# Filler multiplications on TensorE in the norms, token-major products, and two rewritten stages in a twelve-layer kernel

**Profiler page.** The page is one execution under the profiler, slowest core; times in us unless marked ns, Lnnn a source line. Parts: engine busy times, 40 slices in busy tenths (PEclk is TensorE's granted clock), DMA queues, the critical chain, the costliest instruction groups (busy, mean ns, idle before and its releaser), DMA issues. The chain is left out here.

```text
span 1426.2 us, 20482 instructions; the slowest of 8 cores (1407.9 to 1426.2 us)
## 1 busy us (share of the span) xinstructions
PE 1190.0 (83%) x7165; PEld 937.9 (66%) x7165; DVE 962.1 (67%) x1846; ACT 707.2 (50%) x1364; POOL 488.0 (34%) x443
## 2 busy tenths in 40 slices
PE   5887899968878998895589999598777959999866
PEld 2553688735556886674477777476555649999765
DVE  2453788778966887696545545668779756665578
ACT  3204566559965665664223232464556743333254
POOL 0111254102212542273434332246568432221153
PEclk9677899988989999897699999699689969999968
DMA  2102510030045000233000000230312010000030
GB/s 46 40 1 60 179 73 1 1 87 2 2 129 168 1 1 23 76 111 99 1 1 1 1 1 1 89 119 1 121 25 95 1 67 1 1 1 1 1 121 4
DMA packets 35334, 62.54 MB, mean 44 GB/s; under 512 B 7160, under 2 KB 17400, under 8 KB 34976
## 3 DMA queue, kind: packets, MB, share of 16 engines
q1 hardware_dynamic: 35232, 61.24, 14.3%
HBM read 60.93 MB, written 0.29 MB: 43 GB/s over the span
## 5 line engine op out<-in xcount | busy, mean ns | idle before, releaser
L1495 PE MATMUL banks<-moe_a_xn_high,moe_a_w_up_high 128*128 128x512 f32 x256 | 105.5, 412 | 8.2 <-DVE moe_a_combT L577 4.4
L1496 PE MATMUL banks<-moe_a_xn_low,moe_a_w_up_high 128*128 128x512 f32 x256 | 104.2, 407 | 0.0
L1497 PE MATMUL banks<-moe_a_xn_high,moe_a_w_up_low 128*128 128x512 f32 x256 | 103.9, 406 | 0.0
L1110 ACT ACTIVATE moe_b_silu<-banks 128x512 f32<-128x512 f32 x96 | 57.4, 598 | 80.3 <-PE banks L1497 79.8
L1110 ACT ACTIVATE moe_a_silu<-banks 128x512 f32<-128x512 f32 x96 | 57.4, 598 | 78.2 <-PE banks L1497 77.8
L1130 DVE TENSOR_TENSOR moe_b_full<-moe_b_silu,banks 128x512 f32<-128x512 f32 x96 | 65.8, 686 | 40.4 <-ACT moe_b_silu L1110 37.0
L1130 DVE TENSOR_TENSOR moe_a_full<-moe_a_silu,banks 128x512 f32<-128x512 f32 x96 | 65.8, 686 | 39.9 <-ACT moe_a_silu L1110 36.4
L1495 PE MATMUL banks<-moe_a_hidden_high,moe_a_w_down_high 128*128 128x512 f32 x160 | 69.1, 432 | 24.9 <-DVE moe_a_hidden_low L839 17.0
L1134 DVE TENSOR_TENSOR moe_a_hidden_low<-moe_a_full,moe_a_hidden_high 128x512 fp32r<-128x512 f32 x96 | 87.0, 906 | 1.3 <-ACT moe_a_hidden_high L1117 1.3
L1134 DVE TENSOR_TENSOR moe_b_hidden_low<-moe_b_full,moe_b_hidden_high 128x512 fp32r<-128x512 f32 x96 | 86.7, 904 | 1.3 <-ACT moe_b_hidden_high L1117 1.3
L1495 PE MATMUL banks<-moe_b_xn_high,moe_b_w_up_high 128*128 128x512 f32 x192 | 78.9, 411 | 7.0 <-DVE moe_b_combT L577 4.4
(11 more groups left out here) (521 smaller groups left out, 3449.7 us busy)
## 6 DMA issues: line engine op xcount, KB each, us to landing
moe_a_weight<-weights_by_expert SPq DMA_DIRECT2D x24, 512.0 KB, 11.1
moe_b_weight<-weights_by_expert SPq DMA_DIRECT2D x16, 512.0 KB, 9.2
moe_a_raw_up<-in_moe_up SPq DMA_DIRECT2D x2, 1024.0 KB, 10.8
moe_a_raw_down<-in_moe_down SPq DMA_DIRECT2D x2, 1024.0 KB, 13.6
window_slope<-in_win_slope SPq DMA_DIRECT2D x1, 2048.0 KB, 10.8
moe_b_raw_up<-in_moe_up SPq DMA_DIRECT2D x2, 1024.0 KB, 11.1
moe_b_raw_down<-in_moe_down SPq DMA_DIRECT2D x2, 1024.0 KB, 13.8
moe_a_raw_up<-in_moe_up SPq DMA_DIRECT2D x3, 512.0 KB, 6.9
```

Source lines behind the costliest of these rows:

```text
L1110: act.activation(silu[:, k % 2, :], up_slot(k, 0), ACT.Silu).then_inc(silu_done, 1)
L1495: pe.matmul(out, w_high, x_high, start=first, stop=False)
L1496: pe.matmul(out, w_high, x_low, start=False, stop=False)
L1497: return pe.matmul(out, w_low, x_high, start=False, stop=last)
```

**Starting point.**

- time, median of 3 runs: 1425.14 us (1424.6 to 1425.29)
- the profiled execution's own time: 1427.97 us
- its span on the slowest core: 1426.2 us
- spans of the eight cores: 1407.9 to 1426.2 us
- mean granted clock of TensorE: 0.893 (core 6, the slowest)
- TensorE busy: 1190.0 us (83%)
- VectorE busy: 962.1 us (67%)
- ScalarE busy: 707.2 us (50%)
- GpSimd busy: 488.0 us (34%)

**Reference program.**

```python
x = L0_attn_x                                        # (2, 1024, 128)
x = x + 0.5 * _L0_ffn_ref(_layernorm(x), W1, b1, W2, b2)      # relu, hidden 512
x = x + _L0_attn_ref(_layernorm(x), ...)                      # retention, 16 heads of 8, group norm, @ W_o.T
x = x + 0.5 * _L0_ffn_ref(_layernorm(x), W1, b1, W2, b2)
x = x + 0.5 * _L1_ffn_ref(_layernorm(x), ...)                 # 8 gated experts, hidden 512
x = x + _L1_attn_ref(_layernorm(x), ...)                      # window of 128, 16 heads, @ wo.T + bo
x = x + 0.5 * _L1_ffn_ref(_layernorm(x), ...)
x = x + 0.5 * _L2_ffn_ref(_layernorm(x), ...)                 # 8 gated experts, hidden 256
x = x + _L2_attn_ref(_layernorm(x), ...)                      # gated linear attention
x = x + 0.5 * _L2_ffn_ref(_layernorm(x), ...)
x = x + 0.5 * _L3_ffn_ref(_layernorm(x), ...)                 # "choice": experts choose tokens, gelu, hidden 512
x = x + _L3_attn_ref(_layernorm(x), ...)                      # "features", below
x = x + 0.5 * _L3_ffn_ref(_layernorm(x), ...)

# _L3_attn_ref: 16 heads, D = M = 64
def _phi(x, omega):
    proj = jnp.einsum('bhnd,md->bhnm', x, omega)
    norm = 0.5 * jnp.sum(x * x, axis=-1, keepdims=True)
    return jnp.exp(proj - norm) / math.sqrt(M)
phi_q, phi_k = _phi(_heads(x @ wq.T), omega), _phi(_heads(x @ wk.T), omega)
out = phi_q @ cumsum(phi_k^T v);  z = 1 / (phi_q . cumsum(phi_k) + 1e-06)
return (out * z) @ wo.T + bo
```

**Patch.**

1. `keep_busy` multiplies the identity with itself into an unused bank. It is put into the load stage, the norm stages, the feed-forward stage and the group norm, between the waits of TensorE.
2. The output projections of retention and window attention are no longer stages or steps of their own: the norm stage after them multiplies `yT` by `w_out` tile by tile, in the place of turning it. The feed-forward layer multiplies token by token (`hidden` as the weights, `w2` moving), adds to x itself and takes the moments, and the layer behind it uses the short `normalise_stage`.
3. The choice stage is written anew: four chunks of up-products ahead in four banks in place of two, four buffers of `full` in place of two, matrices rounded by ScalarE and their rest taken by GpSimd.
4. The feature attention is written anew: omega is multiplied into the query and key matrices once (`fold_stage`), queries, keys and their arguments are token-major products of rounded parts, the norms come from squares summed by VectorE, and q and k are turned afterwards.
5. Smaller: the gated experts interleave the first splits of matrices and x; the group norm takes its statistics in the chunks before it.

```diff
+def keep_busy(pe, chip, times):
+    for _ in range(times):
+        pe.matmul(chip.psum[:, 7, 3 * P:4 * P], chip.ident[:, :], chip.ident[:, :], start=True, stop=True)

 def norm_stage(...)            # TensorE
             if scale is not None:
                 for t in range(TILES):
-                    turn = nc_t(pe, psum[:, t // 2, t % 2 * P:(t % 2 + 1) * P], chip.yT[:, t * P:(t + 1) * P], chip)
+                    y_ps, yT = pair_of(t // 2)[:, t % 2 * P:(t % 2 + 1) * P], chip.yT[:, t * P:(t + 1) * P]
+                    if attended:
+                        turn = pe.matmul(y_ps, yT, chip.w_out[:, :], start=True, stop=True)
+                    else:
+                        turn = nc_t(pe, y_ps, yT, chip)
                     if t % 2 == 1:
                         turn.then_inc(y_turned, 1)
+            if not attended:
+                keep_busy(pe, chip, 4)
+            pe.wait_ge(moments_done, 1)
+            keep_busy(pe, chip, 3)
             for t in range(TILES):
+                if t % 2 == 0:
+                    pe.wait_ge(affine_ready, t // 2 + 1)
+                    keep_busy(pe, chip, (3, 3, 2, 1)[t // 2])
                 pe.wait_ge(odd_ready if t % 2 else even_ready, t // 2 + 1)
                 ...
+            keep_busy(pe, chip, 3)

 def ffn_stage(...)             # TensorE
-                        mm = pe.matmul(down[:, q, :], w2[:, c, :], hidden[:, c, :], start=(c == 0), stop=(c == NC - 1))
+            def downs(g):
+                for t in range(4 * g, 4 * g + 4):
+                    for c in range(NC):
+                        pe.wait_ge(relu_done, g * NC + c + 1)
+                        mm = pe.matmul(pair_of(t // 2)[:, t % 2 * P:(t % 2 + 1) * P], hidden[:, c, t * P:(t + 1) * P],
+                                       w2[:, c, :], start=(c == 0), stop=(c == NC - 1))
...
+            ups(0)
+            ups(1)
+            downs(0)
+            downs(1)
+            pe.wait_ge(relu_done, GROUPS * NC)
+            keep_busy(pe, chip, 3)

 choice stage                   # TensorE, ScalarE
-                pe.wait_ge(full_done, step * NC + c + 1)          # one chunk of every second bank
+                if k >= AHEAD:                                    # AHEAD = 4
+                    pe.wait_ge(full_done, k - AHEAD + 1)
...
+            for k in range(CHUNKS):
+                if k + AHEAD < CHUNKS:
+                    ups(k + AHEAD)
+                if k % 2 == 0 and k // 2 < ROUNDS:
+                    sum_round(pe, k // 2)
+                down(k)
...
+            for k in range(CHUNKS + 1):
+                if k < CHUNKS:
+                    act.wait_ge(up_done, k + 1)
+                    if k >= HB:                                   # HB = 4; two buffers before
+                        wait_low(act, k - HB)
+                    act.activation(full[:, k % HB, :], up_bank(k), ACT.Gelu).then_inc(full_done, 1)
+                if k >= 1:
+                    round_hidden(k - 1)
+                step = k // NC - 2
+                if k % NC == 0 and 0 <= step < STASHED:
+                    act.wait_ge(down_done, (step + 1) * NC)
+                    act.copy(stash[:, step, :], down_bank(step)).then_inc(put_by, 1)
+                round_weights(k)

+def fold_stage(chip, omega, turned, folded, raw, raw_in, split):
+            for j in range(2):
+                for m in range(BLOCKS):
+                    mm = pe.matmul(product(j)[:, m * P:(m + 1) * P], turned[j][:, m, :], omega[:, :], start=True, stop=True)
+                mm.then_inc(product_done, 1)
...
 def feature_attention(...)     # TensorE
-                for m in range(BLOCKS):                           # BLOCKS = 8; for keys, and for queries
-                    cols = slice(m * P, (m + 1) * P)
-                    mm = pe.matmul(out[:, cols], weights[:, cols], xc[p][:, :], start=True, stop=True)
-                for half in range(2):                             # for key arguments, and for query arguments
-                    cols = slice(half * GROUP, (half + 1) * GROUP)
-                    split_product(pe, arg_ps[:, cols], [part[:, :] for part in omega_parts],
-                                  [flat(part)[:, cols] for part in raw_parts], last=False)
-                    for part, squares in enumerate(square_parts):
-                        mm = pe.matmul(arg_ps[:, cols], half_parts[0][:, :], flat(squares)[:, cols], start=False, stop=(part == 1))
+                project_tokens(pe, q_ps, x_parts[p], split[0]).then_inc(q_done, 1)          # six multiplications
+                project_tokens(pe, q_arg_ps, x_parts[p], folded[0]).then_inc(q_arg_done, 1)
+                project_tokens(pe, k_ps, x_parts[p], split[1]).then_inc(k_done, 1)
+                project_tokens(pe, k_arg_ps, x_parts[p], folded[1]).then_inc(k_arg_done, 1)
+            def turned_queries(n):
+                pe.wait_ge(q_tok_ready, n + 1)
+                pe.wait_ge(z_ready, n + 1)
+                for m in range(BLOCKS):
+                    mm = nc_t(pe, q_turned_ps[:, m * P:(m + 1) * P], q_tok[:, m * P:(m + 1) * P], chip)
+                mm.then_inc(q_turned, 1)

 def group_norm_stage(...)      # TensorE
-            for g in range(GROUPS):
-                pe.wait_ge(normed, g + 1)
-                pe.matmul(psum[:, g, :], w[:, :], y[:, g * GROUP:(g + 1) * GROUP], start=True,
-                          stop=True).then_inc(out_done, 1)
```

More of the change, by code:

```diff
@@ L347, in _, with ups @@
         def _(pe):
-            for pair in range(0, GROUPS // 2):
-                for q in range(2):
-                    g = pair * 2 + q
+            def ups(g):
+                for c in range(NC):
+                    if g > 0:
+                        pe.wait_ge(relu_done, c + 1)
+                    pe.matmul(up[:, c, :], w1[:, c * P:(c + 1) * P], chip.xnT[:, bass.ts(g, GROUP)],
+                              start=True, stop=True).then_inc(up_done, 1)
+            def downs(g):
+                for t in range(4 * g, 4 * g + 4):
@@ L672, in wait_hidden, with matrices_of, rounded_at, low_of @@
             else:
[L673 to L704, removed]
+                eng.wait_ge(low_by_dve, k + 1 - min(k + 1, SHARED) // 2)
+        def matrices_of(e):
+            ups = [] if e == 0 else [(raw_up[:, e, :], [w[:, :] for w in w_up[e % RING]])]
+            return ups + [(raw_down[:, e, :, :], [w[:, :, :] for w in w_down[e % RING]])]
+        def rounded_at(e):
+            return 0 if e == 0 else 2 * e - 1 if e < RING else (e - RING + 1) * EXPERT + AHEAD + 1
+        def low_of(k):
+            return hidden[1][:, k % HB, :], full[:, k % HB, :], hidden[0][:, k % HB, :].bitcast(F32)
         @block.sync
         def _(sp):
-            def load_weight(e):
-                rows = chip.weights_by_expert[e:e + 1, :].to_broadcast([P, T])
-                sp.dma_start(weight[e][:, :], rows).then_inc(weight_loaded[e], 16)
             for buf, array, arrived in ahead[first_loads:]:
@@ L745, in expert @@
-            def expert(pair, p, last):
-                for g in range(GROUPS):
-                    for c in range(NC):
-                        if not (last and g == GROUPS - 1 and c >= NC - 2):
-                            ups(*later(pair, p, g, c, 2))
-                        down_product(pair, p, g, c)
-                        if not early and pair == 0 and p == 0 and g == 0 and c == 1:
-                            route_turn(pe)
-            route_logits(pe)
-            ups(0, 0, 0, 0)
-            ups(0, 0, 0, 1)
@@ new lines, in down @@
+            def down(k):
+                e, g, c = place(k)
+                step = k // NC
+                if k % EXPERT == 0:
+                    pe.wait_ge(w_split, 2 * e + 1)
+                if c == 0 and 2 <= step < STASHED + 2:
+                    pe.wait_ge(put_by, step - 1)
+                elif c == 0 and step >= 2:
+                    pe.wait_ge(scaled_done, step - 1 - STASHED)
+                wait_low(pe, k)
+                split_product(pe, down_bank(step), [w[:, c, :] for w in w_down[e % RING]],
+                              [h[:, k % HB, :] for h in hidden], first=(c == 0), last=(c == NC - 1)).then_inc(down_done, 1)
@@ L769, in _, with round_hidden @@
+            def round_hidden(k):
+                act.wait_ge(full_done, k + 1)
+                if k >= HB:
+                    act.wait_ge(down_done, k - HB + 1)
+                act.copy(hidden[0][:, k % HB, :], full[:, k % HB, :]).then_inc(high_done, 1)
             wait_matrices(act, chip, 0, all_in)
-            for u in range(NU):
-                act.copy(w_up[0][u][0][:, :], raw_up[u][:, 0, :]).then_inc(first_high, 1)
+            act.copy(w_up[0][0][:, :], raw_up[:, 0, :]).then_inc(first_high, 1)
@@ L857, in expert @@
-            def expert(pair, p, last):
-                for g in range(GROUPS):
-                    step = (pair * 2 + p) * GROUPS + g
-                    for c in range(NC):
-                        if not (last and g == GROUPS - 1 and c >= NC - 2):
```

(65 more changed lines are left out.)

876 lines of the change are left out of this document (382 added, 494 removed).

**After the run.** Faster: a run takes 3.4% less time than it did.

| | before | after |
|---|---|---|
| time, median of 4 runs each | 1424.87 us (1423.06 to 1425.29) | 1376.87 us (1374.93 to 1392.34) |
| after / before, with its 95% interval | | 0.9658 (0.9637 to 0.9678) |
| the profiled execution's own time | 1427.97 us | 1377.05 us |
| span of the slowest core | 1426.2 us (core 6) | 1375.3 us (core 3) |
| spans of the eight cores | 1407.9 to 1426.2 us | 1356.6 to 1375.3 us |

The kernel is 48.0 us faster (3.4%). The forecast was 72 us, with a range that holds the measured time.

What follows compares the result with a forecast made beforehand. The prediction took TensorE to bound the feature attention and a chain to bound the choice stage. Choice 27, features 17, outputs 16 and clock 12 us made 72 us less, about 1352 us, range 1318 to 1383 us.

Steps and rivals of the forecast that it cites:

- Outputs and feed-forward: Group norm's projection (4.8 us), window's output stage (about 3.5 us), part of three norms and two feed-forward layers go: together 16 us.
- Choice stage: Four buffers and four banks ahead take most of ScalarE's waits away: about 117 us in place of 143.7, 27 us less.
- Feature stage: Feature attention: cheaper multiplications in each of 8 chunks, 17 us kept after a few new TensorE waits; fold cancels shorter start.
- per-chunk term: Feature attention, per chunk: 9.6 us of products and arguments replaced by 7.2 us of multiplications and transposes, 2.4 us less.
- Fillers: Behind the norms, where TensorE works at 0.50 clock: fillers lift part of these stretches, 12 us less after delays to transposes.
- The way to a slower kernel: Fillers delay transposes 2 us per norm, TensorE idles 5 us per feature chunk: about 1440 us; chance of slower 0.03.

**Why the prediction was right in direction, with a gain half as large again as the measured one.**

The kernel became 48.0 us faster (1376.9 us in place of 1424.9, ratio 0.9658, interval 0.9637 to 0.9678). The forecast was 1352 us, 72 us faster. The main cause of the gain is the two rewritten stages: their layers went from 145.5 to 124.3 us and from 211.1 to 196.3 us, 36 us of about 52 in the traces. With the old choice stage put back alone its layer took 145.8 us again and the kernel 22.8 us longer; with the old feature stage put back alone its layer took 208.3 us and the kernel 15.3 us longer. (These whole-kernel differences, and the 12.9 us below, are against a worked-out reference that is 3 to 4 us too low by the single layers.) The rest comes from the fillers (12.9 us lost when they are left out, 7 to 9 us by the sum of layers) and from the new outputs and feed-forward (5.8 us when they alone are in). For these two parts together the forecast had 28 us; the ten layers outside the rewritten stages are 16 us shorter in the traces.

**Outputs and feed-forward: 16 us forecast, 5.8 us measured. This is the step that failed.** The forecast added up what is removed: 4.8 us for the group norm's projection, 3.5 us for the window's output stage, and about 8 us from three norms and two feed-forward layers. The first two were about right: with this part alone the stretch from the group norm to the next norm went from 10.1 to 10.3 us down to 4.4 to 4.7 us, on every core, and window attention became 4.4 us shorter. (The whole retention layer became 4.0 us shorter, but it scatters by 8 us between cores, with the clock.) The other 8 us did not come; the rest of the kernel became 1 to 4 us longer. In the expert layer behind the feed-forward the norm did become short, but ScalarE then waits for the first expert's matrices, whose loads are issued from 0.85 us after the norm's start, as before. Timeline of the kernel after, where the norm starts at 126.6 us:

```profile
133.10 0.62 ACT L1045 CAST moe_a_w_up_high<-moe_a_raw_up 128x512 fp32r<-128x512 f32 x1 [3.90 <-DMA moe_a_raw_down<-in_moe_down]
...
135.17 0.80 PE L1439 MATMUL banks<-moe_a_xn_high,moe_a_w_up_high 128*128 128x512 f32 x1 [2.55 <-DVE moe_a_xn_low L1101]
...
159.94 0.47 PE L1439 MATMUL banks<-moe_a_xn_high,moe_a_w_up_high 128*128 128x512 f32 x1 [2.61 <-DVE moe_a_combT L627]
```

and of the kernel before, where it starts at 133.0 us:

```profile
140.73 1.14 ACT L1101 CAST moe_a_w_up_high<-moe_a_raw_up 128x512 fp32r<-128x512 f32 x2 [0.27 <-PEq L74]
...
166.70 0.47 PE L1495 MATMUL banks<-moe_a_xn_high,moe_a_w_up_high 128*128 128x512 f32 x1 [2.71 <-DVE moe_a_combT L577]
```

Before, the rounding of the matrices started 7.7 us after the norm with no wait for a transfer; after, 6.5 us, of which 3.9 us are such a wait. The first product begins 2.5 us earlier in its layer (8.6 in place of 11.1 us), but the product that needs the routing results begins at 33.3 us in place of 33.7. Two other chains end last there, the transfers and then VectorE's routing, and the layer takes 155.8 us in place of 155.4. The second feed-forward layer got no shorter either. Before, its two products took four portions of 5.5, 3.6, 3.6 and 3.6 us on the slowest core. With the new order and no fillers they took 9.6 and 7.3 us on one core, 10.7 and 8.7 us on another, and the output product in the norm 3.6 us and more in place of 1.1 to 1.9 us for the turning. The layer takes 28 us in place of 25 until the fillers bring it to 23.8. Most of this is the clock: in one execution of the same code the layer takes 25.9 us on a core with a granted clock of 0.77 and 29.4 us on one with 0.70. About 1 us is the new order itself, because at 0.77 the layer before took 24.9 us.

**Choice stage: 27 us forecast, 20 to 23 us measured.** The mechanism was right: ScalarE's waits for VectorE's rest fell from 20.6 to 8.9 us, and came back to 20.4 us with the old stage. The forecast named the search on VectorE and ScalarE's rounding as limits; VectorE it is. The whole stage from the norm's start, before (core 6) and after (core 3), and two stretches of after, the search among the chunks and the end:

```profile
997.30:1142.90 145.60, 117.95 (x440) 85.59 (x440) 116.38 (x163) 90.89 (x155) 90.12 (x67) 0.87 0.19 59
```
```profile
982.30:1105.90 123.60, 107.67 (x478) 85.85 (x479) 100.47 (x163) 90.60 (x170) 73.11 (x51) 0.96 0.22 70
...
1020.00:1030.00 10.00, 8.69 (x40) 6.99 (x40) 9.62 (x20) 7.32 (x15) 6.81 (x5) 1.00 0.00 0
1030.00:1040.00 10.00, 7.21 (x31) 5.37 (x30) 9.83 (x9) 7.12 (x15) 5.34 (x3) 1.00 0.02 3
...
1080.00:1105.90 25.90, 19.42 (x80) 14.37 (x80) 23.44 (x25) 12.75 (x25) 14.97 (x10) 1.00 0.00 1
```

The columns are length, then busy time (and instructions) of TensorE, its weight loads, VectorE, ScalarE and GpSimd, then the granted clock. In the search VectorE is busy 9.6 and 9.8 of 10 us, at the end 23.4 of 25.9, while TensorE is idle a quarter of that. More buffers cannot help an engine that is full; that VectorE sets the rest of the time is read from these shares, and no run with less work on it tests it. Its work in the stage did fall from 116.4 to 100.5 us with the same number of instructions; a likely reason for part of it is told below. How essential the buffers are was underestimated: the new order with only two of them made the layer 168.4 us, slower than the old stage.

**Feature stage: 17 us forecast, 11 to 15 us measured, by other terms.** The forecast had 2.4 us less per chunk in each of 8 chunks, minus some waits, and nothing at the start, because the fold would give the start back. Measured were 1.5 us per chunk (22.57 to 21.04 us) and 6 us at the start (from the norm's start to the first state products 36.6 us before, 30.6 us after), although the fold takes 8 us of it. Of these 6 us only about 3 are the new stage's: with the old stage put back alone the first state products begin at 33.6 us.

The per-chunk term was too large, and the starts of the multiplications in four steady chunks show where. The full-precision products of queries and keys cost 3.8 us and not 4.5: the forecast divided 18.1 us for 128 records by eight, but the first chunk ran at half clock (3.75 us, then seven times 2.05 us), and records of neighbours overlap. The twenty multiplications of the arguments cost 4.8 us and not 5.1. What came in their place costs 7.0 us and not 7.2. That makes 1.6 us in place of 2.4.

**Fillers: 12 us forecast, 7 to 13 us measured.** The forecast gave no working for its 12 us, so the agreement of the size is partly luck. The mechanism held: the clock behind the norms rose from 0.50 to 1.00 in the third pair's first expert layer, and the norm's own chain did not become longer.

**The way to a slower kernel** was fillers that delay the transposes without raising the clock, and a token-major chain that leaves TensorE idle 5 us per feature chunk. Neither came: TensorE is busy 159.4 of 167.1 us in the steady feature chunks.

**What to carry to other kernels.**

A term of the form "this work is removed" is worth its duration only where nothing else arrives at the same point: before adding it, read in the next stage what arrives second, a transfer issued at a fixed moment or another engine's chain, and keep only the distance to it. A chain that is cut by more buffers gets shorter only down to the busiest engine's work, so add up each engine's busy time in that stretch first; and an issue order that depends on the depth of a ring must not be judged apart from the depth. A mean duration that includes a stretch at half clock overstates what the same work costs in the steady part. And a reference time that is carried over from another chip has to be checked on the layers that the experiment left alone; here it was 3 to 4 us too low, where the differences read from it were 13 to 23 us.

**What the runs showed of the hardware.**

**A VectorE instruction took 2.7 times as long beside GpSimd.** Three lines of the timeline of the kernel after; all tiles are 128x512 of four-byte elements, and both VectorE instructions read two tiles from SBUF:

```profile
1085.15 0.67 DVE L824 TENSOR_TENSOR moe_a_hidden_low<-moe_a_full,moe_a_hidden_high 128x512 fp32r<-128x512 f32 x1
1085.31 1.68 POOL L886 TENSOR_TENSOR y_features<-y_features,moe_a_scaled 128x512 f32<-128x512 f32 x1 [2.44 <-DVE moe_a_scaled L839]
1085.75 1.78 DVE L830 TENSOR_TENSOR moe_a_stash<-moe_a_stash,moe_a_weight 128x512 f32<-128x512 f32 x1
```

The first began before GpSimd's and took 0.67 us. The second began while GpSimd's ran and took 1.78 us; it ended 0.54 us after GpSimd's (1087.53 and 1086.99 us, the latter rough), nearly its own time alone. This repeats through the end of the stage: the same VectorE instruction of L824 takes 0.67 to 0.69 us with no GpSimd instruction beside it, and 1.75 to 1.79 us where it begins 0.33 us after one of L886. Over the whole stage the rest of the hidden values takes 1.03 us in the mean, 1.20 us before:

```profile
L824 DVE TENSOR_TENSOR moe_a_hidden_low<-moe_a_full,moe_a_hidden_high 128x512 fp32r<-128x512 f32 x48 | 48.4, 1028 | 10.2 <-ACT moe_a_hidden_high L796 9.9
```

GpSimd is busy 73.1 us in the stage in place of 90.1, so part of VectorE's 16 us less can be this: 8.0 us of them lie in the 48 instructions of this rest (56.4 and 48.4 us), and 4.2 us in eight instructions of the search on a single column (0.83 and 0.30 us each). No run measured it by itself. The Trainium skill, page "SBUF — State Buffer", section "Who interferes with whom", says that a VectorE instruction with two inputs in SBUF contends with a GpSimd instruction that reads SBUF; the trace agrees (0.67 and 1.78 us).

**Multiplications that nobody reads hold the clock.** In the two stretches of 8 us from the norm's start the granted clock is 1.00 with fillers and 0.50 without. The level 0.50 is 1.2 GHz, and 1.00 is 2.4 GHz. The Trainium skill, page "TensorE: Matmul & The Clock Gate", section "What's actually happening", says that the throttled state is the default and that activity releases it; the trace agrees (0.50 and 1.00). The fillers don't reach everywhere. The third 8 us of the same layer, where TensorE is busy only 4.5 us for want of routing results, are back at 0.69:

```profile
567.50:575.50 8.00, 4.53 (x12) 3.32 (x13) 6.27 (x19) 4.85 (x10) 2.16 (x2) 0.69 0.34 110
```

The retention stage stands at 0.77 from 36 to 102.8 us, busy 58.9 us of 66.8. It is also where the cores of one execution differ most: between 36 and 95 us core 1 was granted 0.86 and core 0 0.71, and the layer took 65.6 and 73.6 us.

**Full-precision products.** Sixteen records of 128x128 in full precision (8 products) took 2.0 us at full clock, 0.25 us a product. In the kernel before, 16 such records took 3.75 us in the first feature chunk, at half clock. A rounded multiplication with 512 columns takes about 0.23 us at full clock.
